# Moving one GpSimd bias addition behind three subtractions in a two-layer graph kernel

## The edit

In POOL's body, `add_b(f, q)` (x1 of batch f plus the output bias, 128x1024 float32) moves from ahead of the low parts of heads 6 and 7 to behind three of them. The instructions are the same in number and shape, and no other engine's order is touched.

```diff
@@ -1678,10 +1678,10 @@  (GpSimd, body)
                 norm_rstd(f, 1)
                 p_low(b, 5, 0)
                 p_low(b, 5, 1)
-                add_b(f, q)
                 p_low(b, 6, 1)
                 p_low(b, 7, 1)
                 p_low(b, 6, 0)
+                add_b(f, q)
                 h_low(f, 1)
                 p_low(b, 7, 0)
                 g_low(f, 0)
```

## The program it belongs to

```python
h = jnp.maximum(_layernorm(x), 0.0)
x = x + relu((adj @ h) @ kernel) * mask          # layer 0; mask: rows of h that are not all zero
h = jnp.maximum(_layernorm(x), 0.0)
qkv = (h @ W_qkv)                                 # layer 1: 8 heads of 64
dots = q @ k.T * 64 ** -0.5                       # masked
attn = softmax(dots) * 0.33 + 0.33 * adj + 0.33 * exp(-adj)
x = x + (attn @ v, heads side by side) @ W_out + b_out
```

## Where the time went without the edit

| what | before |
|---|---|
| median of 3 runs | 1245.96 us (1245.68 to 1249.6) |
| profiled execution, its own time | 1248.2 us |
| span of the profile | 1246.4 us |
| PE busy | 1160.9 us (93%) |
| DVE busy | 1077.0 us (86%) |
| ACT busy | 823.2 us (66%) |
| POOL busy | 575.3 us (46%) |
| granted PE clock, mean | 0.986 |
| chain that ended last | PE 67%, DVE 15%, ACT 9%, issue 6%, DMA 2% |
| the largest DVE lines on that chain | p_s L1295 3%, maxima L1289 3% |

### Profiler output for the unedited kernel

The page is one execution under the profiler, slowest core; times in us unless marked ns, Lnnn a source line. Parts: engine busy times, 40 slices in busy tenths (PEclk is TensorE's granted clock), DMA queues, the critical chain, the costliest instruction groups (busy, mean ns, idle before and its releaser), DMA issues.

```text
span 1246.4 us, 29032 instructions
## 1 busy us (share of the span) xinstructions
PE 1160.9 (93%) x11708; PEld 689.2 (55%) x11708; DVE 1077.0 (86%) x1811; ACT 823.2 (66%) x1260; POOL 575.3 (46%) x287
## 2 busy tenths in 40 slices
PE   3779999999999999999999999999999999999998
PEld 1326565556655556555565555555565555655565
DVE  4768899888989989899898989989899898989975
ACT  3439577585866859567685866848576685956754
POOL 2132646436263553636446263553636346363631
PEclk9879999999999999999999999999999999999999
DMA  3150514306042240604315051240704325060220
GB/s 133 39 124 2 136 40 103 73 3 157 19 117 58 61 115 2 157 19 103 73 25 134 19 131 44 65 112 2 157 19 103 73 43 133 2 152 23 53 69 18
DMA packets 85892, 90.70 MB, mean 73 GB/s; under 512 B 8576, under 2 KB 77312, under 8 KB 85760
## 3 DMA queue, kind: packets, MB, share of 16 engines
q1 hardware_dynamic: 85760, 88.86, 29.7%
HBM read 29.96 MB, written 8.40 MB: 31 GB/s over the span
## 4 chain that ended last, share of the span: by engine, by line
PE 67%; DVE 15%; ACT 9%; issue 6%; DMA 2%; SPq 1%; POOL 0%; ACTq 0%; DVEq 0%; POOLq 0%
PE f_ps L468 29%; PE o_ps L468 10%; PE s_ps L592 5%; PE s_ps L594 5%; ACT p_f L953 4%; PE s_ps L570 4%; PE o_ps L613 4%; PE o_ps L617 3%; DVE p_s L1295 3%; PE o_ps L615 3%; DVE maxima L1289 3%; ACT h_f L870 2%; PE m_ps L627 2%; DVE f_ps L1266 1%; DVE p_s L1299 1%
## 5 line engine op out<-in xcount | busy, mean ns | idle before, releaser
L1652 POOL TENSOR_TENSOR p_s<-p_f,p_s 128x1024 f16<-128x1024 f32 x140 | 304.9, 2187 | 437.7 <-DVE p_s L1295 219.7
L1289 DVE TENSOR_REDUCE maxima<-s_ps 128x2 f32<-128x1024 f32 x256 | 307.1, 1217 | 43.7 <-PE s_ps L570 43.7
L953 ACT ACTIVATE p_f<-s_ps 128x1024 f32<-128x1024 f32 x256 | 254.7, 1019 | 17.6 <-PE s_ps L594 17.6
L592 PE MATMUL s_ps<-qa,ka 128*128 128x512 f16 x512 | 195.5, 382 | 22.2 <-DVE maxima L1289 12.3
L613 PE MATMUL o_ps<-vh,p_s 128*128 128x65 f16 x2048 | 204.3, 194 | 1.0 <-DVE o_pair L1318 0.6
L617 PE MATMUL o_ps<-vh,p_s 128*128 128x65 f16 x2048 | 204.2, 193 | 0.0
L615 PE MATMUL o_ps<-vl,p_s 128*128 128x64 f16 x2048 | 204.0, 192 | 0.0
L613 PEld LDWEIGHTS o_ps<-vh,p_s 128*128 128x128 f16 x2048 | 186.8, 97 | 21.3 <-issue 5.4
L594 PE MATMUL s_ps<-qb,km 66*128 66x512 f16 x512 | 195.5, 382 | 0.0
L615 PEld LDWEIGHTS o_ps<-vl,p_s 128*128 128x128 f16 x2048 | 185.9, 98 | 15.4
L468 PE MATMUL f_ps<-hT,wqkv 128*128 128x512 f16 x768 | 186.5, 383 | 4.1 <-issue 3.0
(11 more groups left out here) (106 smaller groups left out, 1905.9 us busy)
## 6 DMA issues: line engine op xcount, KB each, us to landing
adj_sb<-in_adj SPq DMA_DIRECT2D x16, 1024.0 KB, 6.5
qa<-slab SPq DMA_DIRECT2D x128, 128.0 KB
ka<-slab SPq DMA_DIRECT2D x128, 128.0 KB
xin<-in_x SPq DMA_DIRECT2D x16, 512.0 KB, 8.8
km<-slab SPq DMA_DIRECT2D x64, 128.0 KB
qb<-slab SPq DMA_DIRECT2D x64, 128.0 KB
out<-x SPq DMA_DIRECT2D x15, 512.0 KB, 2.9
mask_all<-mask_bias_rows SPq DMA_DIRECT2D x16, 128.0 KB, 3.5
```

Source lines behind the costliest of these rows:

```text
L592: nc.tensor.matmul(s_ps[:, half, k, :], ka[:, h, cols], qa[:, h, :], start=True, stop=False)
L953: nc.scalar.activation(p_f[:, h % 2, half, :].rearrange("p (k n) -> p k n", k=2), s_ps[:, half], ACT.Exp, scale=DH ** -0.5).then_inc(s_fre ...
L1289: nc.vector.reduce_max(maxima[:, h:h + 2, it], s_ps[:, j % 2], AX_X).then_inc(s_free[j % 2], 1)
L1652: nc.gpsimd.tensor_tensor(p_s[:, h % 2, half, LO, :], p_f[:, h % 2, half, :], p_s[:, h % 2, half, HI, :], ALU.subtract).then_inc(p_lo[half ...
```

## Measured

The edit saved 1.3% of the run time.

| what | before | after |
|---|---|---|
| median | 1247.05 us (1245.68 to 1249.6, 4 runs) | 1229.28 us (1220.09 to 1235.24, 4 runs) |
| ratio to before | | 0.9865 (95% interval 0.982 to 0.9911) |
| span of the profile | 1246.4 us | 1224.8 us |
| DVE busy | 1077.0 us | 1044.7 us |
| PE busy | 1160.9 us | 1161.3 us |

The kernel became 1.3% faster, 17 to 18 us. A second set of four runs, on the chip of experiments 1 to 3, gave a ratio of 0.9888 (0.9827 to 0.9949). The ratios in this document leave out each run more than 1.5% above the fastest of its kernel, in that second set 1250.87 and 1256.33 us of the changed kernel, whose median over all four runs was 1243.10 us beside 1244.80 us for the kernel before. Single runs scatter more than those of the kernel before: over 15 us against 4 in the first set, over 29 against 19 in the second.

The account below looks back on a forecast made before the run. The prediction took a short wait of PE behind the held cast to set the time where the change acts: 1246 us, less 24.0 us removed, with some 2 us given back for small waits, 1246 - 22 = 1224 us, range 1219 to 1236 us.

Parts of the forecast that it names:

- the cast is held until the addition ends, and falls to 0.69 us: DVE's cast of head 6's high part, in each of 15 bodies, falls from 2.82 to about 0.69 us, 2.13 us less.
- 1.60 us of that lie on PE's path, 24.0 us in all: PE's wait before the values product: 1.60 us removed in each of 15 bodies, 24.0 us; the cast's remaining saving is slack.
- the new place of the addition costs nothing: POOL's run before the next rstd gets 2.36 us longer but has 5.12 us idle; nothing is added on the path.
- The strongest case for slower: PE's first product of the next body waits up to 2.36 us, cast stays long: up to 1281 us; chance of slower 0.02.
- some 2 us come off for small waits: Small waits that open once PE runs ahead take some 2 us off the 24.0 us gain.

Follow-up runs that it names:

- experiments 1 to 3: Old kernel with add_b waiting for the cast, 0.9868 of before; changed kernel with the 128x8 copy moved, 1210.81 us; old kernel with that copy moved, 1232.27 us.

## Looking back

### Why the prediction was right, and what it missed

**The main cause.** With the old order DVE's cast of head 6's high part began while POOL added the output bias, and lasted until some 0.55 us after that addition had ended: 2.82 us in place of 0.69 us in the body read, 2.64 to 2.90 us in the 15 bodies of the loop. PE waited 1.4 to 1.7 us for the DVE instruction behind it. With the addition moved, all casts take 0.69 us and of that wait of PE, 24.0 us over the span, 0.2 us is left. That the overlap and not the order was the cause is shown by a kernel that kept the addition in its old place but let it wait for the cast: 1210.27 us, against 1232.27 us with the overlap and 1210.81 us with the addition in its new place. In all three a small DVE copy, of which more below, had been moved out of POOL's way. The first of the three ran on another chip than the two others; its ratio to the kernel before, measured on each chip, says the same: 0.977 (0.9711 to 0.9829), against 0.9892 (0.9857 to 0.9926) and 0.9726 (0.9688 to 0.9764).

**Step: the cast is held until the addition ends, and falls to 0.69 us. Right.** The line's busy time fell from 97.1 to 65.0 us, or 32.1 us = 15 x 2.14 us; 2.13 had been forecast. The Trainium skill, page "SBUF — State Buffer", section "SBUF: two separate sides", says that VectorE and GpSimd have one pair of SBUF ports in common, an exclusive lock that the first to start keeps for its whole instruction; it names VectorE instructions in a two-port mode, or with two SBUF inputs against a GpSimd instruction that reads SBUF. The traces agree: the cast was held for 2.1 us, and a two-input maximum in its place took 3.43 us, where other two-input instructions of this shape take 1.22. In which mode the cast ran, no run here shows.

**Step: 1.60 us of that lie on PE's path, 24.0 us in all. Right.** An undisturbed body went from 72.79 to 71.09 us, 1.70 us, a little more than forecast. The rest of the 2.13 us was slack, as stated.

**Step: the new place of the addition costs nothing. Right.** POOL's idle time ahead of the next rstd shrank from 5.12 to 2.86 us and did not vanish. In the body read, the two DVE subtractions beside the addition in its new place, which each read one tensor from PSUM, kept their 0.68 us. The sum itself is needed late: by the kernel's code DVE reads it two bodies later, not in the following one, or for batch 15 at the end. The strongest case for slower was that head 7's low part and g_low would hold PE up, and that the cast would stay long against the end of the subtraction ahead of it. Neither came. Eleven casts began up to 0.04 us ahead of that end, by the recorded times, and took 0.68 us; in the whole trace of the changed kernel PE waits for POOL in one place, 0.4 us, which the kernel before does not have.

**Step: some 2 us come off for small waits. Mis-sized.** Where nothing else disturbs, with the small copy moved in both, the change is worth 1232.27 - 1210.81 = 21.5 us, close to the 22 forecast, but the term measured 4.1 us: PE reaches the next body earlier and stands there for 6.5 us in place of 2.4, 3.4 us of it for transfers of its operands and 3.1 us in which no releaser shows. A slightly larger gain per body (1.70 for 1.60) made up for it: 15 x 1.70 - 4.1 = 21.4 us.

**What the prediction did not see: a second collision of the same kind.** The forecast of 1224 us missed the measured 1229.28 by 5 us, inside the range. In both kernels a DVE copy of 128x8 begins within 0.04 us of one of POOL's subtractions, and it takes 0.15 us or 2.13 us; that it depends on which goes first is inferred. The long form makes a body about 2 us longer, and 3.5 to 4 us where the clock falls behind it. It was there before the change, in 7 of 14 bodies, but the prediction followed only the long cast and did not look for other held rows of DVE. Moving that copy lowered the changed kernel to 1210.81 us (0.9726 of the kernel before, where it had been 0.9888 on the same chip) and its scatter to 7 us, and the kernel before to 0.9892 of its time. In the profiles of the unaltered pair long copies became no more frequent (7 of 14 bodies before; 5 and 6 of 14 in two profiles after), and dips of the clock came with 2 of the 7 before and with 4 of the 5 and 2 of the 6 after, so no trend can be read from them. The kernel that waited for the cast, with the small copy in its old place, had 14 long copies of 14 and 9 dips in its profile, of an execution of 1252.51 us. I take the long copies for the reason why the gain came out as 14 to 18 us and not 21.5; this is not shown, since the slower runs of the changed kernel were not profiled.

That the measured time fell inside the range was partly luck. The toss of the small copy was not in the prediction, and in the second set of runs two of four, 1250.87 and 1256.33 us, lay above the range, as did their median of 1243.10 us, 1.7 us below the kernel before. With the copy moved in the changed kernel, every run lay below every run of the kernel before on that chip (at most 1215.21 beside at least 1240.78 us).

### What to carry to other kernels

An instruction that lasts just as long as a neighbour on another engine, and in other places a fraction of it, is not slow but held: look for such pairs (here a cast with 686 ns at the median and 2899 ns at most, beside GpSimd's addition of 2.36 us), and if the engine behind it is on the path, move the other engine's work that nobody waits for into a stretch where this engine's instructions keep their length beside it, as those that read PSUM did here. Search for all of them, tiny ones too: a 0.15 us copy at the wrong moment cost a body as much as the cast, some 2 us, and since its collision was a toss within hundredths of a microsecond it also made the measurements scatter. Even with the addition and the copy both moved, one body still had a 0.68 us addition held for 2.61 us. A test of such a cause is cheap: leave the order as it is and add one wait that rules the overlap out.

### What the runs showed of the hardware that I had not expected

The price of a wait of PE is not only its length. Where PE waited 1.4 to 1.7 us behind the held cast, the granted clock stayed at 1.00 (14 of 14 bodies with the small copy moved). Behind waits of 1.7 to 1.9 us for the maxima, at another place of the body, it fell in 17 of the 32 bodies that had them in four profiles. With the cast replaced by a two-input maximum PE waited 2.0 to 2.2 us, and the clock fell in 12 of 14 bodies, where six products took 2.45 us instead of 1.47 and the body 1.5 us more. So about 0.5 us more of waiting per body went with a rise from 1232.27 to 1259.17 us, 27 us, of which the waits alone account for about 8 us (15 x 0.5) and the dips for about 18 (12 x 1.5). The two times are from different chips; the spans of the two profiles differ by 24.9 us. Why one wait brings a dip and the next does not is open: in that kernel one wait of 2.20 us had none behind it, and others of the same length had one.

The Trainium skill, page "TensorE: Matmul & The Clock Gate", section "Part 1: The HAM clock gate (the "warmup" mystery)", says that the clock of the PE array has just two states, 1.2 and 2.4 GHz, set by its recent activity; the bodies with a dip and their longer products agree with that.
